# Layout of the attention output, place of the values, and order of the last two projections

### What does this kernel compute?

```python
def _L1_attn_ref(x, w_qkv, temperature, w_out, b_out):
    b, n, _ = x.shape                      # 16, 123, 128 here
    qkv = x @ w_qkv
    q, k, v = jnp.split(qkv, 3, axis=-1)
    q = q.reshape(b, HEADS, n, HEAD_DIM)   # 8 heads of 64; so are k and v
    ...
    scores = jnp.einsum('bhnd,bhmd->bhnm', q, k) * jnp.exp(temperature)
    mask = jnp.eye(n, dtype=bool)
    scores = jnp.where(mask, mask_value, scores)
    attn = jax.nn.softmax(scores, axis=-1)
    out = jnp.einsum('bhnm,bhmd->bhnd', attn, v)
    out = out.reshape(b, n, HEADS * HEAD_DIM)
    return out @ w_out + b_out
...
h = h + _L1_attn_ref(_layernorm(h, axis=-1), ...)
h = h + _L1_ffn_ref(_layernorm(h, axis=-1), ...)
```

### Which lines change?

- `avT` is written as (j t) in place of (t j): ScalarE evicts the 64 partitions of the first batch of a pair (64x984), VectorE those of the second, in place of 128x492 each. The projection reads a contiguous block of 123.
- `vtok` moves from the space it shared with `es` to the space of the first mixture's expert weights `ew1` and `ew2`, and the wait of ScalarE for the stores goes.
- The last group of values is projected one place earlier. The projections of pairs 6 and 7 are issued after the scores of pair 0, both in banks 0 to 3; ScalarE and VectorE evict them after the third and the fourth block of exponents of pair 0.

```diff
-        vtok = [arena[0:L, o + BG * F1 * n:o + BG * F1 * (n + 1)].rearrange("p (b c) -> p b c", b=BG) for n in range(2)]
-        assert o + 2 * BG * F1 <= NSLOT * 2048 + 128
+        ew = WB["ew1"][0]
+        vtok = [wb[0:L, ew + BG * F1 * n:ew + BG * F1 * (n + 1)].rearrange("p (b c) -> p b c", b=BG) for n in range(2)]
...
+        AV0 = 2 * 512 + 20
         PROJ = (("v", 0), ("qk", 0), ("qk", 1), ("v", 1), ("qk", 2), ("qk", 3),
-                ("v", 2), ("qk", 4), ("qk", 5), ("v", 3), ("qk", 6), ("qk", 7))
+                ("v", 2), ("qk", 4), ("v", 3), ("qk", 5), ("qk", 6), ("qk", 7))
+        N_EARLY = 10
 
         def proj_bank(n):
 
-            return 4 if n % 2 == 0 else 0
+            return 4 if n % 2 == 0 and n < N_EARLY else 0
...
-                    kind, i = PROJ[n - 2]
+                    kind, i = PROJ[n - 1 if n >= N_EARLY else n - 2]
...
                     if i == 0:
-                        pe.wait_ge(q4_ev, 2 * NP - 2)
-                        pe.wait_ge(k4_ev, 2 * NP - 2)
+                        pe.wait_ge(q4_ev, 2 * NP - 6)
+                        pe.wait_ge(k4_ev, 2 * NP - 6)
+                        pe.wait_ge(v_evA, 2 * G)
+                        pe.wait_ge(v_evD, 2 * G)
...
-                        last = mm(ps[2 + p][0:L, 0:D], avT[rows].rearrange("p (t j) -> p j t", j=J)[:, j, :],
+                        last = mm(ps[2 + p][0:L, 0:D], col(avT[rows], j),
                                   wo2[rows, j * D:(j + 1) * D], start=j == 0, stop=j == J - 1)
...
-            for n in range(1, len(PROJ)):
+            for n in range(1, N_EARLY):
                 projections(n)
             pe.wait_ge(bf_s, 2)
             scores(0)
+            for n in range(N_EARLY, len(PROJ)):
+                projections(n)
             pe.wait_ge(q4_ev, 2 * NP)
             pe.wait_ge(k4_ev, 2 * NP)
...
             def output(i):
-                act.wait_ge(av_mm, 2 * i + 1)
-                fn(avT[:, 0:4 * L], ps[2][:, 20:512], ACT.Copy).then_inc(o_evA, 1)
+                act.wait_ge(av_mm, 2 * i + 2)
+                fn(avT[0:DH].rearrange("p (j t) -> p j t", j=J),
+                   psum[0:DH, AV0:AV0 + CH].rearrange("p (t j) -> p j t", j=J), ACT.Copy).then_inc(o_evA, 1)
...
-            for n, (kind, i) in enumerate(PROJ):
+            for n, (kind, i) in enumerate(PROJ[0:N_EARLY]):
                 (values if kind == "v" else queries)(i, proj_bank(n))
...
-            for store in v_st:
-                act.wait_ge(store, 64)
-            for i in range(NP + 1):
+            exponents(0, 0)
+            exponents(0, 1)
+            exponents(0, 2)
+            queries(NP - 2, 0)
+            exponents(0, 3)
+            queries(NP - 1, 0)
+            for i in range(1, NP + 1):
...
             def output(i):
                 dve.wait_ge(av_mm, 2 * i + 2)
-                V.tensor_copy(avT[:, 4 * L:], ps[3][:, 0:4 * L]).then_inc(o_evD, 1)
+                V.tensor_copy(avT[DH:].rearrange("p (j t) -> p j t", j=J),
+                              psum[DH:, AV0:AV0 + CH].rearrange("p (t j) -> p j t", j=J)).then_inc(o_evD, 1)
...
+            for u in range(4):
+                maximum(0, u)
+            reciprocals(0, 0)
+            reciprocals(0, 1)
+            reciprocals(0, 2)
+            keys(NP - 2, 0)
+            reciprocals(0, 3)
+            keys(NP - 1, 0)
+            for i in range(1, NP + 1):
```

More of the change, by code:

```diff
@@ L185, in build @@
         es = [[arena[0:L, o + CH * (2 * n + p):o + CH * (2 * n + p + 1)] for p in range(2)] for n in range(2)]
-        vtok = [arena[0:L, o + BG * F1 * n:o + BG * F1 * (n + 1)].rearrange("p (b c) -> p b c", b=BG) for n in range(2)]
-        assert o + 2 * BG * F1 <= NSLOT * 2048 + 128
+        ew = WB["ew1"][0]
+        vtok = [wb[0:L, ew + BG * F1 * n:ew + BG * F1 * (n + 1)].rearrange("p (b c) -> p b c", b=BG) for n in range(2)]
+        assert ew + 2 * BG * F1 <= WB["ew2"][1] and o + 4 * CH <= NSLOT * 2048 + 128
         esT = [region(0, CH, L, off=CH * p) for p in range(2)]
@@ L626, in weighted @@
                         for p in range(2):
-                            o0 = 2 * 512 + 20 + hh * L
+                            o0 = AV0 + hh * L
                             last = mm(psum[p * DH:(p + 1) * DH, o0:o0 + L], vm[2 * i + p][:, hh * DH:(hh + 1) * DH],
@@ L938, in _ @@
                     z_high_1(3)
-            for store in v_st:
-                act.wait_ge(store, 64)
-            for i in range(NP + 1):
+            exponents(0, 0)
[5 more added lines that the diff above has]
+            for i in range(1, NP + 1):
                 if i < NP:
                     exponents(i, 0)
-                if i > 0:
-                    weights_across(i - 1, 0)
+                weights_across(i - 1, 0)
                 if i < NP:
@@ L948, in _ @@
                     exponents(i, 2)
-                if i > 0:
-                    weights_across(i - 1, 1)
+                weights_across(i - 1, 1)
                 if i < NP:
                     exponents(i, 3)
-                if i > 0:
-                    output(i - 1)
+                output(i - 1)
                 if i in (5, 7):
```

### What does the profiler show before the change?

The page is one execution under the profiler, slowest core; times in us unless marked ns, Lnnn a source line. Parts: engine busy times, 40 slices in busy tenths (PEclk is TensorE's granted clock), DMA queues, the critical chain, the costliest instruction groups (busy, mean ns, idle before and its releaser), DMA issues.

```text
span 446.9 us, 6866 instructions
## 1 busy us (share of the span) xinstructions
PE 335.3 (75%) x2321; PEld 267.4 (60%) x2322; DVE 234.1 (52%) x629; ACT 200.7 (45%) x570; POOL 161.2 (36%) x200
## 2 busy tenths in 40 slices
PE   0249699587072999977997189999999525989893
PEld 0139599544071655767996168888898522656663
DVE  5995757718627433373776044455553372444442
ACT  1423451483560733362673576667682301333331
POOL 0515910414671700082000253335351105567653
PEclk9999899889555999986999589999999755999998
DMA  8900000000000000003999810072701202122120
GB/s 307 387 10 1 0 2 0 2 1 0 0 1 1 0 0 1 0 0 92 177 144 131 165 20 1 1 309 95 279 1 47 68 2 70 34 68 71 57 58 6
DMA packets 26767, 29.19 MB, mean 65 GB/s; under 512 B 17138, under 2 KB 22229, under 8 KB 26224
## 3 DMA queue, kind: packets, MB, share of 16 engines
q1 hardware_dynamic: 24896, 24.75, 21.5%
q0 software_dynamic: 1840, 4.03, 3.3%
HBM read 21.72 MB, written 7.55 MB: 66 GB/s over the span
## 4 chain that ended last, share of the span: by engine, by line
PE 47%; DVE 20%; DMA 8%; POOL 8%; ACT 8%; issue 5%; SPq 3%; POOLq 0%; DVEq 0%; ACTq 0%
PE ps L359 9%; PE ps L640 7%; DMA v_rows<-arena 5%; PE ps L601 4%; PE ps L628 3%; PE ps L715 3%; PE ps L511 3%; PE ps L534 3%; DMA arena<-rows,take 3%; PE ps L730 3%; ACT arena L779 2%; SPq L336 2%; POOL rs L1013 2%; DVE arena L1154 2%; PE ps L596 2%
## 5 line engine op out<-in xcount | busy, mean ns | idle before, releaser
L359 PE MATMUL ps<-cc,arena 123*123 123x123 f32 (+5 forms) x435 | 69.0, 296 | 60.0 <-ACT arena L779 21.9
L359 PEld LDWEIGHTS ps<-cc,arena 123*123 123x123 f32 (+5 forms) x435 | 54.6, 168 | 89.3 <-issue 46.9
L1071 POOL TENSOR_TENSOR arena<-arena,sums 123x492 f32<-123x492 f32 x32 | 32.2, 1006 | 91.9 <-DVE sums L1359 91.9
L920 ACT ACTIVATE arena<-ps,nmax 123x123 f32<-123x123 f32 x128 | 44.5, 378 | 13.1 <-DVE nmax L1354 13.1
L1007 POOL TENSOR_SCALAR shift<-mv 123x4 f32<-123x4 f32 x20 | 6.7, 337 | 95.7 <-DVE mv L1119 94.9
L779 ACT ACTIVATE arena<-arena,shift,rs 123x128 f32<-123x128 f32 x64 | 26.3, 486 | 22.2 <-POOL shift L1014 22.2
L640 PE MATMUL ps<-wo,wa_sb 64*123 64x128 f32 x256 | 31.5, 396 | 0.9 <-DVE wa_sb L1367 0.9
L1083 POOL DMA_INDIRECT arena<-rows,take x23 | 22.6, 984 | 26.1 <-DVE take L1449 19.4
L965 ACT ACTIVATE arena<-ps 128x128 f32<-128x128 f32 x23 | 6.4, 278 | 56.9 <-PE ps L359 56.9
L640 PEld LDWEIGHTS ps<-wo,wa_sb 64*123 64x123 f32 x256 | 30.0, 322 | 1.9 <-issue 1.1
L1093 POOL DMA_INDIRECT out<-arena,give x23 | 23.1, 1005 | 21.3 <-DVE arena L1473 14.8
(11 more groups left out here) (228 smaller groups left out, 796.2 us busy)
## 6 DMA issues: line engine op xcount, KB each, us to landing
arena<-fw SPq DMA_DIRECT2D x2, 2048.0 KB, 10.0
v_rows<-arena SPq DMA_DIRECT2D x4, 960.0 KB
arena<-v_rows SPq DMA_DIRECT2D x4, 960.0 KB
arena<-fb SPq DMA_DIRECT2D x1, 2560.0 KB, 10.0
wb_sb<-wb SPq DMA_DIRECT2D x1, 2392.0 KB, 14.8
arena<-xT SPq DMA_DIRECT2D x4, 500.0 KB, 7.3
rows<-arena SPq DMA_DIRECT2D x8, 240.0 KB
arena<-wc SPq DMA_DIRECT2D x1, 832.0 KB, 8.4
```

The source lines that it names most:

```text
L359: return nc.tensor.transpose(out, in_, ident[0:p, 0:p])
L920: last = fn(col(es[i % 2][u % 2], 4 * (u // 2) + a), ps[4 + u][0:L, a * L:(a + 1) * L], ACT.Exp, bias=nmax[:, u, a:a + 1], accum_out=sums[ ...
L1071: nc.gpsimd.tensor_tensor(half, half, sums[:, 2 * (i % 2) + 1, u, :, None].to_broadcast([L, 4, L]), ALU.mult).then_inc(es_n, 1)
```

### What were the times without the change?

| | before |
|---|---|
| median of 3 runs | 448.19 us (447.23 to 448.98) |
| the profiled execution | 448.68 us, span 446.9 us, mean granted clock 0.89 |
| busy: TensorE matmuls / weight loads | 335.3 us (75%) / 267.4 us (60%) |
| busy: VectorE, ScalarE, GpSimd | 234.1 us (52%), 200.7 us (45%), 161.2 us (36%) |
| chain that ended last: output projection, L640 | 7% of the span |
| chain: DMA v_rows<-arena, the store of the values | 5% |

### What was predicted before the run?

The prediction took TensorE to bound the attention loop from 267 to 333 us. Its terms, 14 + 5 + 2 - 1.5 = 19.5 us gained, gave 428.5 us, 8 times in 10 between 423 and 435.

### Did it help?

The kernel now needs 3.2% less time.

| | before | after |
|---|---|---|
| median | 448.59 us (447.23 to 449.46, 4 runs) | 434.45 us (433.15 to 434.87, 4 runs) |
| ratio to before | | 0.9683, 95% interval 0.9649 to 0.9717 |
| span of the profiled execution | 446.9 us | 431.3 us |
| busy: TensorE matmuls / weight loads | 335.3 / 267.4 us | 323.1 / 254.6 us |

The change made the kernel 14.1 us faster. In the code after, the scores are L606 (L601 puts their mask into PSUM), the output projection L645, the projections of queries and keys L566 with their evictions L914 on ScalarE and L1351 on VectorE, the exponents L927, the transposes L362, the weighted values L633, and the evictions to `avT` L937 and L1376.

What follows compares the result with a forecast made beforehand.

Steps and rivals of the forecast that it cites:

- The cause, the strided weight read: Output projection: avT in the projection's order brings 32 matmuls from 3.94 to about 2.2 us; eight projections give 14 us.
- The loop is bound by TensorE: Attention loop, 267 to 333 us: TensorE's lines follow each other without a gap, about 11.1 us per period.
- The price of the evictions: Evictions to avT: ScalarE's 600 ns become about 1.1 us, VectorE's about 1.2; hidden except 0.5 us, plus 1 for stalls.
- The layout as a whole: Attention loop: 14 us gained by eight projections, less 1.5 us for the longer evictions.
- The router and experts follow the last pair: After the attention loop: the router and experts follow the last pair, so nearly all of 19.5 us is on the path.
- The start of the loop: Before the loop: without the 9.14 us store wait, scores(0) start some 5.4 us earlier; about 5 us gained.
- about 16 us after scores(0), as before: Start of the loop: scores(1) keep this distance because the moved evictions stand behind exponents.
- The 2 us from the first iteration: First loop iteration: slowed by a lower clock and starved, it gives back 2 us more.
- The rival of the prediction: Loop: stride doesn't slow L640; longer evictions and late projections stall, ending near 451 us; chance of slower 0.02.

Runs made afterwards that it cites:

- two variants with the same start: The kernel after with the whole old layout of avT, 445.49 us; and the kernel after with only the projection's strided read put back, 446.55 us.

### Why was the prediction right, and where it was not?

The time fell within the forecast range (423 to 435 us), but just inside its upper end: 434.45 us where 428.5 was forecast as the likeliest, a gain of 14.1 us in place of 19.5. The main cause of the gain is that the weights of the output projection are read contiguously. What is missing is at the start of the loop over pairs.

- **The cause, the strided weight read: right, and it is the main cause of the measured outcome.** The forecast was that the output projection is slow because its weights are read eight elements apart, and that a contiguous read brings its 32 matmuls from 3.9 to 2.2 us. They came to 1.94 us: the weight load of 64x123 fp32 fell from 322 to 182 ns. With the new layout alone the kernel took 436.41 us, 11.2 us less than the 447.59 us of the kernel before beside it. With the kernel after and only the strided read put back it took 446.55 us, 12.1 us more than the kernel after, or 13.5 by the ratios to the kernel before, 0.9984 and 0.9683. So most of the 14.1 us hangs on that one access pattern. The Trainium skill bears on it, in "Advanced Engine Details and Errata", section "Memory Cachelines": SBUF is read in lines of 16 bytes, and an access that goes to another line each time pays. Eight fp32 elements are 32 bytes, so every element of the strided weights lies in another line; the trace agrees, with 322 ns against 182 or 183 ns.
- **The loop is bound by TensorE, so each microsecond of the projection shortens the period: right.** The period fell from 11.12 to 9.20 us, by as much as the projection (3.87 to 1.94 us). Two of the six periods fell by less, to 10.04 us.
- **The price of the evictions, 64x984 in place of 128x492: right in kind, too small in size.** ScalarE's took 983 ns where 1.1 us had been forecast, VectorE's 1186 where 1.2. In two periods VectorE's eviction, the statistics of a group of batches and the maxima stand in a row, and these periods are 0.84 us longer than the others; with the strided read put back, and so a period of 11.12 us, the same evictions hid there too. The last two projections wait 0.39 and 1.37 us for VectorE's eviction, before 0 and 0.85. That is 2 x 0.84 + 0.39 + 0.52 = 2.6 us where 1.5 had been allowed.
- **The layout as a whole: the sum was right partly by luck.** Forecast were 14 - 1.5 = 12.5 us. The trace shows 8 x 1.93 = 15.4 us for the projections and 2.6 us for the evictions, together 12.8, and from the third scores to the end of the last projection the loop is 12.7 us shorter (79.4 to 66.7 us). One term was too small by 1.4 us and the other by 1.1, and they cancel.
- **The router and experts follow the last pair, so that the gain reaches the end: right.** Behind the last projection it is 101.2 us before and 101.4 after.
- **The start of the loop: the terms that failed.** The forecast was 5 us for the dropped wait and the late projections together, and 2 us more from the first iteration. With the old layout put back, these parts alone took 445.49 us: 2.1 us less than before, and with an interval that just reaches none. One step of it held: the first scores start about 5.5 us earlier, by the two projections moved away (5.9 us in the traces, with some luck in the clock). The step that failed is the second scores "about 16 us after scores(0), as before". It was 17.74 us in the trace of the kernel after and 18.5 and 18.6 us in two variants with the same start, where it was 15.8 before. TensorE stood 4.50 us until ScalarE and VectorE had evicted the projection of pair 6 behind three blocks of exponents, then did the projection of pair 7 in 4.50 us (2.8 us would be its time at full clock, but the granted clock was 0.50 for the first 3 us of it), and stood 2.54 us more for its eviction.
- **The 2 us from the first iteration did not come either.** The forecast was that this iteration, slow before by a low clock and by waiting, would be 2 us shorter. TensorE met the second scores at the low clock again: the granted clock was 0.50 from 251.1 to 257.3 us, behind the idle time of 2.54 us, as it was in the kernel before from 246.0 to 259.2 us. The iteration took 12.10 us in this trace against 11.20 before, but 10.7 us in the two variants with the same start, so it changed by between 0.9 us more and 0.5 us less.
- **What the forecast had not seen: two parts of the change work against each other.** Dropping the wait for the stores, with the values moved as it needs, is worth some 7 us by itself: with the new layout and all projections ahead of the first scores the kernel took 429.07 us, against the 436.41 us of the new layout alone. The late projections take most of it back. Side by side the kernel after took 434.08 us and the same kernel with all projections first 428.53 us, 5.5 us less. The two late projections fill the time of the first exponents. But the second scores need the exponents of two blocks only; without the late projections TensorE waits 3.34 us for them, and it is 17.3 or 18.6 us from the first to the third scores, in place of 29.3 to 29.8. The way over the late projections and their evictions, in one bank group and behind the exponents, is 11 to 12.5 us longer in the traces and saves 5.5 us of projections ahead of the first scores.
- **The rival of the prediction** (the stride isn't the cause, and the longer evictions stall the loop, 451 us) fell: with the strided read alone put back the loads took 323 ns and the gain of the layout was gone, and the longer evictions cost 1.1 us in that variant against the one with the whole old layout.

How much of the 5.5 us is the longer way and how much the lowered clock wasn't separated by a run. In the trace of the kernel after, the projection at the lowered clock cost 4.50 - 2.8 = 1.7 us of it.

### What carries over to other kernels?

Where TensorE sets the pace, compare the mean weight load of each matmul line with that of a line of the same shape: here 322 ns against 183 pointed at a strided operand. Have the eviction that writes it pay for the order, on engines that have idle time in each period, and ask again whether they still have it once the period is shorter. When a wait is taken away, look at what stands next in each engine's queue before filling the gap with other work: work put into a gap delays whatever is issued behind it, together with its evictions. Here that cost 11 to 12.5 us and saved 5.5.

### What did the hardware show unexpectedly?

- The strided weight load halved the pace of the whole matmul: 3.87 us for 32 instructions against 1.94, thus 121 ns each against 61, although its own duration fell only from 322 to 182 ns with the contiguous read, and although the moving operand and the output were the same in both.
- Reading PSUM eight elements apart didn't make the evictions long: ScalarE took 983 ns for 984 elements per partition, 1.00 ns each, and 600 ns for 492 contiguous ones, 1.22 ns each. Partitions and length differ between the two, and no run has the long eviction without the stride, so a small price could hide in it.
- The granted clock fell after idle times of a few us, and how long it then stayed low isn't told by their length. In the kernel after, TensorE stood 4.50 us and then ran at 0.50 for 3 us; it stood 2.54 us and ran at 0.50 for more than 6 us. In the kernel before it stood 12.52 us and ran at 0.50 for about 4 us. With all projections first it stood 3.34 us and ran at 0.50 for about 3 us in one trace; in another of the same kernel it stood 3.37 us and ran at 0.50 for about 6 us.
